# Attention queries and keys from one fp32r product over stacked high and low halves

## What was changed

The normed inputs are split into a high fp32r part and a low rest on GpSimd (`halve`), written to DRAM, and read back (`restack`) so that a group's 128 rows hold its 32 features four times: high, high, low, low. One 128-row weight matrix per product, shared by all groups, holds the weights' high part in the first and third 32 rows and their low part in the others, and the product is fp32r. Three sequences are halved and restacked in layer norm 1's block, the rest in the attention block, three sequences ahead, through a ring of four. The weight preparation on VectorE has 8 small products where there were 32, and two more for the halves. The 4 MB of FFN weights, which were loaded during layer norm 1, are loaded in the attention block, behind the fourth restack. The layer norms share semaphores.

```diff
-            wqk = sba("wqk", [P, 2, G, P])
+            wqf = sba("wqf", [P, 2, P])
+            wtmp = sba("wtmp", [P, 2, P], F32R)
+            wqk = sba("wqk", [P, 2, P], F32R)
+            xs2 = sba("xs2", [P, 2, 2, T], F32R)
+            RING = 4
+            stack = sba("stack", [P, RING, G, T], F32R)
+            halvesd = nc.dram_tensor("att_halves", (B, 2, P, T), F32, kind="Internal").ap()
...
+            EARLY = 3
+            def halve(pool, v, b):
+                if b >= 2:
+                    pool.wait_ge(spilled, 16 * (b - 1))
+                part = xnT[:, bass.ts(b, T)].rearrange("p (u d) -> p u d", u=2)
...
+                v.step(pool.tensor_tensor(high, part, ones, ALU.mult))
+                pool.tensor_tensor(low, part, high.bitcast(F32), ALU.subtract).then_inc(halved, 1)
+            def restack(sp, b):
+                sp.wait_ge(halved, b + 1)
+                sp.dma_start(halvesd[b].rearrange("k p t -> p k t"), xs2[:, b % 2, :, :].bitcast(F32)).then_inc(spilled, 16)
+                sp.wait_ge(spilled, 16 * (b + 1))
+                for j in range(4):
+                    sp.dma_start(stack[32 * j:32 * j + 32, b % RING, :, :].bitcast(F32),
+                                 halvesd[b, j // 2].rearrange("(g i) t -> i g t", g=G)).then_inc(stacked[b % RING], 16)
+            def early_halves(pool, stored_a, stored_b):
+                pool.wait_ge(stored_a, 1)
+                pool.wait_ge(stored_b, 1)
+                v = Tally(pool, hchain)
+                for b in range(EARLY):
+                    halve(pool, v, b)
...
-                for dst, src in ((b1n[:, :], ...
-                    sp.dma_start(dst, src).then_inc(w_in, 16)
+                for b in range(EARLY):
+                    restack(sp, b)
...
-                    for h in range(H):
-                        g, r = h // R, h % R
-                        out = wqk[:, k, g, 32 * r:32 * r + 24].rearrange("p (n o) -> p n o", n=3)
+                    for r in range(R):
+                        out = wqf[:, k, 32 * r:32 * r + 24].rearrange("p (n o) -> p n o", n=3)
...
+                v.step(dve.tensor_scalar(wtmp[:, :, :], wqf[:, :, :], col(WSGN), None, ALU.mult))
+                v.done(dve.scalar_tensor_tensor(out=wqk[:, :, :], in0=wqf[:, :, :], scalar=col(WKEEP),
+                                                in1=wtmp[:, :, :].bitcast(F32), op0=ALU.mult, op1=ALU.add))
...
+                @block.sync
+                def _(sp):
+                    for b in range(EARLY, B):
+                        if b >= RING:
+                            sp.wait_ge(qk_full, (b - RING + 1) * G)
+                        restack(sp, b)
+                        if b == EARLY:
+                            ...  # the FFN weights' loads
...
                     def project_qk(b, g):
-                        xs = xnT[:, bass.ts(b, T)]
+                        if g == 0:
+                            pe.wait_ge(stacked[b % RING], 64 * (b // RING + 1))
                         for k in range(2):
-                            last = pe.matmul(bank[1][:, k * T:(k + 1) * T], wqk[:, k, g, :], xs, start=True, stop=True)
+                            last = pe.matmul(bank[1][:, k * T:(k + 1) * T], wqk[:, k, :], stack[:, b % RING, g, :],
+                                             start=True, stop=True)
                         last.then_inc(qk_full, 1)
...
                             columns(b * G + g, g)
+                            if g == 1 and b + EARLY < B:
+                                halve(pool, v, b + EARLY)
```

More of the change, by code:

```diff
@@ L36 @@
 C_ID, C_HM, C_MS, C_MT, C_ONES, C_SAME, C_COL, C_HMT, C_END = 0, 128, 144, 272, 400, 528, 656, 672, 800
-QSGN, QKEEP, KSGN, KKEEP, KBIAS, EPSC, ONEC, ZEROC = range(8)
+QSGN, QKEEP, KSGN, KKEEP, KBIAS, EPSC, ONEC, ZEROC, WSGN, WKEEP, HEADC = range(11)
 def constants():
@@ L59, in constants @@
     col[:, ONEC] = 1.0
+    col[:, WSGN] = np.where((p // 32) % 2 == 1, -1.0, 1.0)
+    col[:, WKEEP] = (p // 32) % 2 == 1
+    col[p, HEADC + row // DH] = 1.0
     return c
@@ L106, in build @@
         x = sb("x", [P, NT, D])
+        out_written = ctx.enter_context(nc.semaphore("out_written"))
         xnT = sb("xnT", [P, TOK])
@@ L122, in measure, with layernorm @@
                 dve.bn_stats(halves[:, at, :].rearrange("p a s -> p (a s)"), x[:, at, :].rearrange("p a d -> p (a d)"))
-        def layernorm(name, sync, tensor, scalar, vector, when=(0, 0, 0), quantize=None, arrived=None, follow=None, place=None):
+        (ln_measured, ln_rooted, ln_scaled, ln_normed_a, ln_normed_b, ln_quantized, ln_turned, ln_stored_a, ln_stored_b,
+         ln_chain) = (
+            ctx.enter_context(nc.semaphore(f"ln_{n}")) for n in
+            "measured rooted scaled normed_a normed_b quantized turned stored_a stored_b chain".split())
+        ln_runs = {"layers": 0, "chain": 0}
+        def layernorm(name, sync, tensor, scalar, vector, when=(0, 0, 0), quantize=None, arrived=None, follow=None, place=None, pooled=None):
             s, sbl, sem = stage(name)
@@ L135, in layernorm @@
                 off = sbl("off", [P, NT])
[L136 to L139, removed]
+                past = LNCH * ln_runs["layers"]
+                ln_runs["layers"] += 1
                 NA = 4
@@ L144, in _ @@
                         sync(sp)
+                    if pooled is not None:
+                        @block.gpsimd
+                        def _(pool):
+                            pooled(pool, ln_stored_a, ln_stored_b)
                     @block.vector
                     def _(dve):
-                        v = Tally(dve, chain)
+                        v = Tally(dve, ln_chain)
+                        v.n = ln_runs["chain"]
                         def moments(c):
@@ L157, in moments @@
                                 last = dve.bn_aggr(mv[:, u, :], halves[:, u, :])
-                            last.then_inc(measured, 1)
+                            last.then_inc(ln_measured, 1)
                         def scales(c):
                             at = slice(c * LNT, (c + 1) * LNT)
-                            dve.wait_ge(rooted, c + 1)
+                            dve.wait_ge(ln_rooted, past + c + 1)
                             v.step(dve.reciprocal(inv[:, at], dev[:, at]))
                             dve.scalar_tensor_tensor(out=off[:, at], in0=mv[:, at, 0], scalar=-1.0, in1=inv[:, at],
-                                                     op0=ALU.mult, op1=ALU.mult).then_inc(scaled, 1)
+                                                     op0=ALU.mult, op1=ALU.mult).then_inc(ln_scaled, 1)
                             if c >= 2:
-                                dve.wait_ge(turned, c - 1)
+                                dve.wait_ge(ln_turned, past + c - 1)
                             for k in range(NA, LNT):
@@ L171, in scales @@
                                                          inv[:, u:u + 1], ALU.subtract, ALU.mult)
-                            last.then_inc(normed_b, 1)
+                            last.then_inc(ln_normed_b, 1)
                         def store(c):
-                            dve.wait_ge(turned, c + 1)
+                            dve.wait_ge(ln_turned, past + c + 1)
                             at = (c * LNT + 4) * P
@@ L180, in store @@
                                 last = dve.tensor_copy(to, order(bank[(2 * c + 1) % 4][:, :]))
-                            last.then_inc(stored_b, 1)
+                            last.then_inc(ln_stored_b, 1)
                         if arrived is not None:
@@ L192, in _ @@
                             if quantize is not None:
[L193 to L196, removed]
+                                dve.wait_ge(ln_normed_a, past + c + 1)
+                                dve.wait_ge(ln_normed_b, past + c + 1)
+                                quantize(dve, v, xn[:, c % 2].rearrange("p k d -> p (k d)"), LNT * D).then_inc(ln_quantized, 1)
+                                dve.wait_ge(ln_quantized, c + 1)
                             if c >= 1:
@@ L199, in _ @@
                         store(LNCH - 1)
+                        ln_runs["chain"] = v.n
                     @block.scalar
@@ L204, in root @@
                             at = slice(c * LNT, (c + 1) * LNT)
-                            act.wait_ge(measured, c + 1)
-                            act.activation(dev[:, at], mv[:, at, 1], ACT.Sqrt, bias=col(EPSC)).then_inc(rooted, 1)
+                            act.wait_ge(ln_measured, past + c + 1)
+                            act.activation(dev[:, at], mv[:, at, 1], ACT.Sqrt, bias=col(EPSC)).then_inc(ln_rooted, 1)
                         def norm(c):
-                            act.wait_ge(scaled, c + 1)
+                            act.wait_ge(ln_scaled, past + c + 1)
                             if c >= 2:
-                                act.wait_ge(turned, c - 1)
+                                act.wait_ge(ln_turned, past + c - 1)
                             for k in range(NA):
```

(62 more changed lines are left out.)

## What the kernel has to compute

```python
# x: (16, 256, 128), float32; layer norm over the features comes first
xh = x.reshape(b, t, h, c)                                  # h = 16, c = 8
scale = d ** (-0.25)
q = jnp.einsum('bthc,oc->btho', xh, Wq) * scale
k = jnp.einsum('bthc,oc->btho', xh, Wk) * scale
v = jnp.einsum('bthc,oc->btho', xh, Wv)
scores = jnp.einsum('bihc,bjhc->bhij', q, k)
scores = jnp.where(j > i, -jnp.inf, scores)
attn = jax.nn.softmax(scores, axis=-1)
y = jnp.einsum('bhij,bjhc->bihc', attn, v).reshape(b, t, d)
return y @ Wu.T + bu
# then: layer norm, a gated FFN of 8 experts, layer norm, a delta-rule attention,
# layer norm, an FFN with blockwise FP4 quantization
```

## The kernel as it stood

| | |
|---|---|
| median time of 3 runs | 1400.16 us (1399.22 to 1401.12) |
| profiled execution: its time, its span | 1393.15 us, 1391.3 us |
| busy over the span: TensorE, VectorE, ScalarE, GpSimd | 82%, 78%, 58%, 7% |
| window 200 to 300 us (attention): TensorE, VectorE, ScalarE, GpSimd busy | 89.41, 70.10, 55.02, 12.49 us |
| granted TensorE clock, 0 to 20, 20 to 40, 40 to 60, 200 to 300 us | 1.00, 0.91, 0.92, 1.00 |
| projection product (line 406) from 100 to 400 us | 56.5 us busy, 200 records |
| a 256 KB transfer to the output, issue to landing | 2.2 us (median) |

### One profiled run, no edit

The page is one execution under the profiler, slowest core; times in us unless marked ns, Lnnn a source line. Parts: engine busy times, 40 slices in busy tenths (PEclk is TensorE's granted clock), DMA queues, the critical chain, the costliest instruction groups (busy, mean ns, idle before and its releaser), DMA issues. The chain is left out here.

```text
span 1391.3 us, 20356 instructions
## 1 busy us (share of the span) xinstructions
PE 1144.4 (82%) x6939; PEld 852.8 (61%) x6939; DVE 1079.2 (78%) x3063; ACT 806.2 (58%) x1505; POOL 101.3 (7%) x261
## 2 busy tenths in 40 slices
PE   2888888888878789999999987969888887512885
PEld 2455555555556567788888864548777776412665
DVE  7667676676646758877777775869999999797897
ACT  3455555555547779899999976745444444012541
POOL 0111111111102200000000000000000000000431
PEclk9999999999977999999999997989999999755997
DMA  6000000000000013211111100000000000000001
GB/s 197 1 2 1 1 1 2 1 1 1 2 1 1 1 33 88 73 47 47 46 47 52 47 23 1 1 0 1 1 1 1 1 1 1 1 16 0 8 24 31
DMA packets 22055, 27.97 MB, mean 20 GB/s; under 512 B 1680, under 2 KB 11520, under 8 KB 21952
## 3 DMA queue, kind: packets, MB, share of 16 engines
q1 hardware_dynamic: 21952, 26.67, 6.3%
HBM read 24.44 MB, written 2.23 MB: 19 GB/s over the span
## 5 line engine op out<-in xcount | busy, mean ns | idle before, releaser
L1104 DVE TENSOR_TENSOR ffn_hl<-ffn_hid,ffn_hh 128x512 fp32r<-128x512 f32 x256 | 172.6, 689 | 89.9 <-ACT ffn_hh L1046 87.8
L607 ACT ACTIVATE att_prob<-bank 128x384 f32<-128x384 f32 x256 | 111.6, 488 | 145.7 <-PE bank L434 145.7
L1038 ACT ACTIVATE ffn_hid<-bank,ffn_b1T 128x512 f32<-128x512 f32 x256 | 175.9, 687 | 30.9 <-PE bank L944 23.7
L1585 ACT ACTIVATE delta_kwq<-bank 128x512 f32<-128x512 f32 x192 | 107.1, 605 | 121.8 <-DVE delta_corr L1615 82.3
L684 DVE TENSOR_REDUCE att_mx<-bank 128x3 f32<-128x384 f32 x256 | 130.1, 551 | 56.7 <-PE bank L420 56.7
L1046 ACT ACTIVATE ffn_hh<-ffn_hid 128x512 fp32r<-128x512 f32 x256 | 161.9, 632 | 8.2
L1532 PE MATMUL bank<-delta_kq,delta_sel 128*128 128x256 f32 x512 | 116.2, 381 | 0.0
L942 PE MATMUL bank<-ffn_xh,ffn_w1h 128*128 128x512 f32 x256 | 105.7, 413 | 0.0
L1532 PEld LDWEIGHTS bank<-delta_kq,delta_sel 128*128 128x128 f32 x512 | 96.2, 190 | 12.5
L960 PE MATMUL bank<-ffn_hh,ffn_w2h 128*128 128x512 f32 x256 | 100.4, 392 | 2.8 <-DVE ffnw_w1n L1138 2.4
L943 PE MATMUL bank<-ffn_xh,ffn_w1l 128*128 128x512 f32 x256 | 102.0, 398 | 0.0
(11 more groups left out here) (229 smaller groups left out, 2508.5 us busy)
## 6 DMA issues: line engine op xcount, KB each, us to landing
ffnw_w1n<-gates SPq DMA_DIRECT2D x64, 256.0 KB, 3.2
x<-in_L_attn_x SPq DMA_DIRECT2D x4, 512.0 KB, 6.4
ffnw_w2n<-in_L_ffn_w SPq DMA_DIRECT2D x1, 2048.0 KB
out_x<-x SPq DMA_DIRECT2D x8, 256.0 KB, 2.2
const<-in_const SPq DMA_DIRECT2D x1, 400.0 KB
fp_wdn<-in_L_ffn_w_down SPq DMA_DIRECT2D x1, 176.0 KB, 2.4
gates<-ffn_gT SPq DMA_DIRECT2D x8, 16.0 KB
fp_wgn<-in_L_ffn_w_gate SPq DMA_DIRECT2D x2, 64.0 KB, 1.8
```

The costliest lines, as they stand in the source:

```text
L607: act.activation(prob[:, g % 2, r, :], bank[A_BANK + r][:, 0:3 * P], ACT.Exp).then_inc(p_ready, 1)
L1038: act.activation(hid[:, n % 4, :], bank[n % 4][:, :], ACT.Gelu_apprx_tanh, bias=b1T[:, n:n + 1]).then_inc(hid_ready, 1)
L1104: dve.tensor_tensor(hl[:, n % 4, :], hid[:, n % 4, :], hh[:, n % 4, :].bitcast(F32), ALU.subtract).then_inc(hl_ready, 1)
L1585: act.activation(to[:, e:e + 2], bank[RING[m % EARLY]][:, :].rearrange("p (e m b) -> p e m b", e=2, b=B), ACT.Identity).then_inc(spread_in, 1)
```

## A guess before measuring

It took the loop from masks through scores, ScalarE's exponentials and split, and VectorE's join and maxima as the bound, gaining about nothing. Start 3 us later, prologue some 2 us shorter: net plus 1 us, less any loop gain; 1400 us, 1391 to 1407.

## Measured

The kernel now needs 0.65% more time.

| | before | after |
|---|---|---|
| median of 20 runs | 1400.22 us | 1411.56 us (1402.42 to 1417.60) |
| ratio, 95% interval | | 1.0065 [1.0048, 1.0082] |
| profiled execution: its time, its span | 1393.15, 1391.3 us | 1404.36, 1402.6 us |
| first product of the attention block starts | 35.03 us | 39.13 us |
| 8th group of attention, 64th group | 78.56, 386.31 us | 82.98, 398.34 us |

The ratio is an estimate from all the runs of both kernels and not the quotient of the two medians, which is 1.0081. A group's time is here the start of GpSimd's first operation for it (the one that writes `att_mh`). At the end of attention the changed kernel is 11.37 us late, which is all that the two profiled executions differ by (11.2 us) and as much as the medians do (11.34 us).

A forecast was written before the change was run, and what follows sets the result against it.

The forecast's parts named there:

- The projection hangs beside the loop: Attention: the 1.13 us projection ends before VectorE's maxima release the next burst, so it is not on the loop.
- TensorE time turns into idle time before the masks, and the loop gains about nothing: Attention: a shorter product, some 0.8 us less per group, idles TensorE about 50 us; the steady loop gains about nothing.
- the opposite risk: Lower granted clock for a less busy TensorE, or later round trips: near 1406 us; slower was given 0.28.
- GpSimd and the transfers cost nothing in the loop: Attention: two GpSimd operations of about 0.72 us per sequence, engine 12% busy, transfers three sequences ahead: no cost.
- The block of layer norm 1 ends 3 us later: Start: three serial DRAM round trips on SyncE, each some 4.5 us, end the block near 37 instead of 33.8.
- The prologue wins 2 us: Prologue before the attention loop: two products on the path, one of 2.08 us, lose some 2 us together.

## Review

### Why the prediction was wrong

**The main cause.** The kernel took 1411.56 us where 1400 was forecast, and the larger part of the loss is the clock. The shorter product left TensorE more idle time in a loop that waits for VectorE, and its granted clock fell from 1.00 to 0.92 in the mean, in stretches at 0.50, 1.2 GHz. At that level the outputs, turned maxima and masks, which are on the loop, slow down (the outputs from 0.62 to 1.04 us): 13 of 56 groups grew by 0.34 to 0.70 us, 7.6 us in all. Beside it, attention started 4.1 us late. The clock is shown from both sides: the kernel before, with nothing changed but its float32 product replaced by a bfloat16 one of the same shape over the identity, took 1408.53 us against 1399.60 (ratio 1.0072 [1.0056, 1.0089]), with the clock at 0.92 and the loop at 315.97 us instead of 307.75; and the changed kernel with its product issued four times over had the clock at 1.00 and the loop's pace of before (301.59 against 301.62 us for 55 groups), and took 1404.60 us, a ratio of 1.0025 where the change had 1.0065.

**"The projection hangs beside the loop": right.** At the full clock a group takes 5.27, 5.43 or 5.79 us in both kernels, though the product fell from 1.13 to 0.50 us. The saving was put at 0.8 us a group and measured 0.63.

**"TensorE time turns into idle time before the masks, and the loop gains about nothing": the step that failed.** Idle time came, less of it before the masks than the 50 us forecast (TensorE's waits for the maxima rose by 22.8 us, from 47.1 to 69.9), but it was priced at zero: the loop lost 7.61 us, by the clock. A fall of the clock stood in the prediction as the opposite risk, near 1406 us, beside late round trips, as one or the other; both happened. The Trainium skill, page "TensorE: Matmul & The Clock Gate", section "Part 1: The HAM clock gate", says that the throttled clock is the default state and that activity releases it, and it lists two states. The trace agrees: slices read 0.50 or 1.00, with a transition between, and a slice with idle time lies ahead of each of the 13 falls. The windows of the kernel before already held the hint, with 0.61 from 36 to 38 us and 0.50 from 38 to 40, when TensorE was busy for 0.59 and 1.48 us:

```profile
36.00:38.00 2.00, 0.59 (x3) 0.18 (x1) 0.41 (x2) 1.07 (x3) 0.00 (x0) 0.61 0.00 0
38.00:40.00 2.00, 1.48 (x4) 1.22 (x5) 0.46 (x2) 0.00 (x0) 0.00 (x0) 0.50 0.00 0
```

**"GpSimd and the transfers cost nothing in the loop": right.** Without the halving and the restacks of sequences 3 to 15 the loop took 315.63 us, with them 315.36.

**"The block of layer norm 1 ends 3 us later": right in kind, 4.1 us in size.** Attention's first product came at 39.13 us instead of 35.03, as three round trips one after another on SyncE held the block until 37.7 us, 6 us after the layer norm was done. The round trips themselves were sized well: the three took 13.3 us where 13.5 were forecast, and began 0.9 us later than forecast. The preparation won 2.6 us instead of 3.3. With one restack in that block and the other two behind it, attention started at 33.24 us, and layer norm 2 at 408.07 instead of 413.06.

**"The prologue wins 2 us": 1.2 us, and gone at the 8th group.** Of the two products on the path the second fell from 2.08 to 0.80 us, but the first only from 1.03 to 0.99, at 0.50 of the clock (the product just ahead of it took 1.22 us against 0.70), so the first group came 2.90 us late after a start 4.10 us late. After the longer wait and with the shorter products TensorE's clock was 0.54 in the mean from 35 to 60 us (before 0.86), and the 8th group came 4.42 us later than before, more than the late start of 4.1 us. With the product issued four times and only the first sequence restacked in layer norm 1's block, the kernel took 1396.70 us, ratio 0.9985 [0.9967, 1.0004]: the clock and the late start are the whole loss that can be measured.

### What to carry to other kernels

Work taken off an engine that is busy but not on the path need not be free when the engine is TensorE, as this kernel shows: look whether what is left keeps its clock up, slice by slice, and price what of its work is on the path at the lower level too. A test that costs one line is to issue the shortened product several times: if the granted clock rises and the kernel gets faster, the clock was the loss. What runs in a block of its own, if only on SyncE, holds the next block; leave in it only what the next one needs first.

### What the runs showed that was not expected

- Padding speeds up: eight fp32r records of 128x256 in a group (1.21 us) gave 1404.60 us where two (0.50 us) gave 1411.56.
- A partial cure moved the loss: with the product issued twice attention won 7.50 us up to its 63rd group, and its end, at a clock of 0.50 from 390 to 410 us, lost 7.48.
- The code behind attention computes the same in all eight kernels, yet in their profiled executions it took between 989.5 us (after) and 999.8 us (before with the short product) from the begin of layer norm 2 to the end of the span. This too goes with the clock: over the first 50 us of that stretch the granted clock was 0.76 in the four executions that took 989.5 to 993.0 us, and 0.63 or 0.64 in the four that took 995.0 to 999.8. It need not belong to the kernel: the 20 runs of the changed kernel spread from 1402.42 us (mean clock 0.922) to 1417.60 (0.900). What decides it was not tried; it is as large as the effect under study, so a change in one stage is better read from that stage than from the whole time.
- A spill of 256 KB to DRAM landed after 2.1 us, a restack of 128 KB after 2.7 us (medians). The third spill and restack kept SyncE from 33.08 to 37.72 us, 4.6 us, which made three in a row dear at the start. The Trainium skill, page "DMA: Bandwidth & Descriptors", section "Anatomy of one DMA — SWDGE (gpsimd) path", gives a fixed cost of about 2.0 us for a transfer on the path from GpSimd. The 2.1 us lies near it, but these transfers were issued by SyncE, and no run here tests that figure.
